# An expert attention stage in another order of work, with part of a split made by GpSimd

### Which function is being tuned?

```python
def expert_step(acc, params):
    qw, qb_, kw, kb_, vw, vb_, ow, ob_, g = params
    q = (x @ qw.T + qb_).reshape(B, S, H, Dh).transpose(0, 2, 1, 3)
    k = (x @ kw.T + kb_).reshape(B, S, H, Dh).transpose(0, 2, 1, 3)
    v = (x @ vw.T + vb_).reshape(B, S, H, Dh).transpose(0, 2, 1, 3)
    scores = jnp.einsum('bhqd,bhkd->bhqk', q, k) * scale
    p = jax.nn.softmax(scores, axis=-1)
    o = jnp.einsum('bhqk,bhkd->bhqd', p, v)
    o = o.transpose(0, 2, 1, 3).reshape(B, S, E) @ ow.T + ob_
    return (acc + o * g[..., None], None)
```

### Which lines change?

The plan becomes one flat list of steps for a round, with TensorE's steps grouped so that steps with the same tile shape stand together: 57 runs of one shape in a round in place of 89. `maxima` and `attend` no longer alternate strictly. Slots are still given out in turn (three), by the new order. The steps that other engines do for a product (`project_taken`, `out_normed`, `max_split` and so on) have places of their own in the list. The four pieces of a projection stand together. ScalarE no longer writes the high part of a projection out of PSUM: it copies PSUM once, to `raw` in SBUF, and GpSimd makes the high part by a copy from `raw` and then the low part by the subtraction as before. A round covers steps of pairs n-1 to n+3, so that there is one more round of set-up. The routing steps are tied to named steps in place of gaps.

```diff
-PLAN = {
-    0: (("values", -1, 13), ("turn_out", -1, 2),),
...
-    38: (("project", 2, 1, 0), ("project", 2, 1, 1),),
-    40: (("project", 2, 1, 2), ("project", 2, 1, 3),),
-    43: (("values", 0, 8), ("project", 2, 2, 0),),
-    44: (("project", 2, 2, 1),),
...
-}
+PLAN = (
+    ("values", 0, 3), ("evacuate", 0, 0),
+    ("maxima", 1, 13), ("attend", 0, 11),
+    ("maxima", 1, 14), ("project", 2, 2, 0), ("project", 2, 2, 1), ("project", 2, 2, 2), ("project", 2, 2, 3),
+    ("attend", 0, 12),
+    ("maxima", 1, 15),
+    ("maxima", 1, 16), ("values", 0, 4), ("project_taken", 2, 2), ("attend", 0, 13), ("values", 0, 5), ("attend", 0, 14),
+    ("attend", 0, 15),
+    ("maxima", 1, 17), ("project_taken", 2, 3), ("project", 2, 3, 0), ("project", 2, 3, 1), ("project", 2, 3, 2),
+    ("project", 2, 3, 3),
+    ("maxima", 1, 18), ("attend", 0, 16), ("attend", 0, 17), ("out_normed", 0, 0), ("values", 0, 6), ("turn_out", 0, 0),
+    ("maxima", 1, 19), ("attend", 0, 18), ("values", 0, 7), ("turn_norm", -1, 1),
+    ("maxima", 1, 20), ("evacuate", 0, 1), ("norm_taken", -1, 1), ("attend", 0, 19),
+    ("maxima", 1, 21), ("values", 0, 8), ("attend", 0, 20),
+    ("maxima", 1, 22), ("values", 0, 9), ("attend", 0, 21),
+    ("maxima", 1, 23), ("project", 3, 0, 0), ("project", 3, 0, 1), ("project", 3, 0, 2), ("project", 3, 0, 3),
+    ("maxima", 1, 24), ("project_taken", 3, 0), ("out_normed", 0, 1), ("attend", 0, 22), ("turn_out", 0, 1),
+    ("maxima", 1, 25), ("attend", 0, 23), ("attend", 0, 24), ("max_split", 1, 0), ("project_v", 1, 1, 0),
+    ("project_v", 1, 1, 1), ("project_v", 1, 1, 2), ("project_v", 1, 1, 3),
+    ("maxima", 1, 26), ("values_taken", 1, 1), ("attend", 0, 25),
+    ("maxima", 1, 27), ("values", 0, 10), ("attend", 0, 26), ("max_taken", 1, 0), ("evacuate", 0, 2),
+    ("maxima", 1, 28), ("row_max", 1, 0), ("values", 0, 11), ("attend", 0, 27),
+    ("maxima", 1, 29), ("out_normed", 0, 2), ("attend", 0, 28), ("turn_out", 0, 2), ("values", 0, 12),
+    ("maxima", 1, 30), ("attend", 0, 29),
+    ("maxima", 1, 31), ("add", -1, 0, 0), ("add", -1, 0, 1), ("add", -1, 0, 2), ("max_split", 1, 1), ("add", -1, 0, 3),
+    ("attend", 0, 30),
+    ("maxima", 2, 0), ("attend", 0, 31), ("values", 0, 13), ("attend", 1, 0), ("added_up", -1, 0),
+    ("maxima", 2, 1), ("values", 0, 14), ("attend", 1, 1),
+    ("maxima", 2, 2), ("project", 3, 1, 0), ("project", 3, 1, 1), ("project", 3, 1, 2), ("project", 3, 1, 3),
+    ("project_taken", 3, 1),
+    ("maxima", 2, 3), ("attend", 1, 2), ("values", 0, 15),
+    ("maxima", 2, 4), ("attend", 1, 3),
+    ("maxima", 2, 5), ("add", -1, 1, 0), ("add", -1, 1, 1), ("added_up", -1, 1), ("add", -1, 1, 2), ("add", -1, 1, 3),
+    ("evacuate", 0, 3), ("attend", 1, 4),
+    ("maxima", 2, 6), ("attend", 1, 5), ("values", 1, 0), ("max_taken", 1, 1), ("row_max", 1, 1),
+    ("maxima", 2, 7), ("attend", 1, 6),
+    ("maxima", 2, 8), ("values_taken", 2, 0), ("project_v", 2, 0, 0), ("project_v", 2, 0, 1), ("project_v", 2, 0, 2),
+    ("project_v", 2, 0, 3),
+    ("maxima", 2, 9), ("attend", 1, 7),
+    ("maxima", 2, 10), ("values", 1, 1), ("turn_norm", 0, 0), ("attend", 1, 8),
+    ("maxima", 2, 11), ("values", 1, 2), ("norm_taken", 0, 0), ("attend", 1, 9),
+    ("maxima", 2, 12), ("attend", 1, 10), ("out_normed", 0, 3), ("turn_out", 0, 3),
+)
...
     steps = []
-    for i in range(STEPS):
-        steps += at.get(2 * i, [])
-        steps += [("maxima", n + 1, i)] * (0 <= n + 1 < PAIRS)
-        steps += at.get(2 * i + 1, [])
-        steps += [("attend", n, i)] * (0 <= n < PAIRS)
+    for kind, ahead, *arg in PLAN:
+        step = (kind, n + ahead, *arg)
+        if 0 <= n + ahead < PAIRS:
+            steps += ROUTE_BEFORE.get(step, []) + [step]
     return steps
...
-ROUNDS = range(-2, PAIRS + 1)
+ROUNDS = range(-3, PAIRS + 1)
...
+SLOT_LIST = [s for n in ROUNDS for s in round_steps(n) if s[0] in ("maxima", "attend")]
+SLOTS = {s: s[2] % 2 if s[:2] == ("maxima", 0) else i % 3 for i, s in enumerate(SLOT_LIST)}
...
             def pair_free(r, kind, m, a):
 
                 before = slot_before(kind, m, a)
-                if kind == "maxima" and m == 1 and a == 1:
+                if (kind, m, a) == ROUTE_OVER:
...
-            def project(r, m, a, i):
-                if i < PIECES - 1:
-                    return
-
+            def project_taken(r, m, a):
                 r.wait(misc_made, misc_count, m, "project", a)
-                if m >= 1:
-
-                    r.wait(qk_moved[a // 2], moved_count, m - 1)
+
+                r.wait(low_ready, lambda m: project_count(m, a) - 2, m)
                 w = a % 2
                 bias = wqk[:, 4 * KC * P + w * KC + a // 2:4 * KC * P + w * KC + a // 2 + 1]
-                nc.scalar.activation(parts[:, a, 0, :], SH, ACT.Identity, bias=bias).then_inc(high_ready, 1)
-                r.wait(low_ready, lambda m: project_count(m, a) - 2, m)
                 nc.scalar.activation(raw[:, a % 2, :], SH, ACT.Identity, bias=bias).then_inc(raw_ready, 1)
...
-            def project(r, m, a, i):
-                if i < PIECES - 1:
-                    return
-
+            def project_taken(r, m, a):
                 r.wait(raw_ready, project_count, m, a)
+                if m >= 1 and a % 2 == 0:
+
+                    r.wait(qk_moved[a // 2], moved_count, m - 1)
+                nc.gpsimd.tensor_copy(parts[:, a, 0, :], raw[:, a % 2, :]).then_inc(high_ready, 1)
+                r.wait(high_ready, project_count, m, a)
                 if m >= 2 and a % 2:
```

More of the change, by code:

```diff
@@ L746, in round_steps @@
-def round_steps(n):
[L750 to L769, removed]
-    steps = []
-    for i in range(STEPS):
-        steps += at.get(2 * i, [])
-        steps += [("maxima", n + 1, i)] * (0 <= n + 1 < PAIRS)
-        steps += at.get(2 * i + 1, [])
-        steps += [("attend", n, i)] * (0 <= n < PAIRS)
+PLAN = (
[41 more added lines that the diff above has]
+)
@@ new lines @@
+ROUTE_BEFORE = {}
+for b, a in enumerate((0, 1, 2, 3)):
+    ROUTE_BEFORE["project", 0, a, 0] = [("route_hidden", None, b)]
+ROUTE_BEFORE["maxima", 0, 0] = [("route_norm", None, None)]
+for b in range(B):
+    ROUTE_BEFORE["maxima", 0, 2 + 2 * b] = [("route_turn", None, b)]
+ROUTE_BEFORE["maxima", 0, 10] = [("route_logits", None, None)]
+for i in range(PICKS):
+    ROUTE_BEFORE["maxima", 0, 12 + 2 * i] = [("route_pick", None, i)]
+for b in range(B // 2):
+    ROUTE_BEFORE["maxima", 0, 24 + b] = [("route_gates", None, 2 * b + i) for i in range(2)]
@@ L776, in round_steps @@
+for j in range(T // 4):
+    ROUTE_BEFORE["maxima", 0, 26 + j] = [("route_bias", None, 2 * j + i) for i in range(2)]
+def round_steps(n):
+    steps = []
+    for kind, ahead, *arg in PLAN:
+        step = (kind, n + ahead, *arg)
+        if 0 <= n + ahead < PAIRS:
+            steps += ROUTE_BEFORE.get(step, []) + [step]
     return steps
-ROUNDS = range(-2, PAIRS + 1)
+ROUNDS = range(-3, PAIRS + 1)
 MISC = ("turn_out", "row_max", "turn_norm", "project", "add", "project_v")
@@ L783 @@
 MISC_AT = {step: i for i, step in enumerate(MISC_LIST)}
-ROUTE_LIST = [s for n in (-2, -1) for s in round_steps(n)
+ROUTE_LIST = [s for n in ROUNDS[:4] for s in round_steps(n)
               if s[0] in ("route_hidden", "route_turn", "route_logits", "route_gates", "route_bias")]
@@ L800, in score_tile @@
     return g, k, p
+SLOT_LIST = [s for n in ROUNDS for s in round_steps(n) if s[0] in ("maxima", "attend")]
+SLOTS = {s: s[2] % 2 if s[:2] == ("maxima", 0) else i % 3 for i, s in enumerate(SLOT_LIST)}
+SLOT_BEFORE, SLOT_LAST = {}, {}
+for s in SLOT_LIST:
+    SLOT_BEFORE[s] = SLOT_LAST.get(SLOTS[s])
+    SLOT_LAST[SLOTS[s]] = s
+ROUTE_OVER = next(s for s in SLOT_LIST if SLOTS[s] == 2)
 def pair_slot(kind, m, a):
-    if kind == "maxima" and m == 0:
-        return a % 2
-    return (2 * STEPS * (m - (kind == "maxima")) + 2 * a + (kind == "attend")) % 3
+    return SLOTS[kind, m, a]
 def slot_before(kind, m, a):
[L812 to L818, removed]
+    return SLOT_BEFORE[kind, m, a]
 class Rounds:
@@ L964, in project, with values_taken, added_up @@
                     move_split(r, m, a // 2)
-            def project_v(r, m, half, i):
-                if i == PIECES - 1 and half == 0 and m % B == 0 and m < PAIRS - B:
+            def values_taken(r, m, half):
+                if half == 0 and m % B == 0 and m < PAIRS - B:
                     r.wait(v_taken, value_count, m, half)
                     load(wv[(m // B + 1) % 2], io["e_v"][m // B + 1], wv_in)
-            def add(r, m, half, i):
-                if i == PIECES - 1 and half == 0 and m % B == 0 and m < PAIRS - B:
-                    r.wait(misc_made, misc_count, m, "add", half)
+            def added_up(r, m, half):
+                if half == 0 and m % B == 0 and m < PAIRS - B:
+                    r.wait(added, value_count, m, half)
                     load(wo[(m // B + 1) % 2], io["e_o"][m // B + 1], wo_in)
@@ L979, in _ @@
                 sp.dma_start(out, src).then_inc(r_loaded, 16)
```

(43 more changed lines are left out.)

### Where does the old version spend its time?

One profiled execution on the slowest core, in us unless ns is written; L12 is line 12 of the kernel. 1 busy time (PEld: TensorE's weight loads), 2 busy tenths in 40 slices (PEclk: granted clock), 3 DMA queues, 4 the chain that ended last, 5 costly groups with the idle time before them and its releaser, 6 DMA issues. The chain is left out here.

```text
span 2596.2 us, 34647 instructions
## 1 busy us (share of the span) xinstructions
PE 2464.1 (95%) x13524; PEld 1204.3 (46%) x13524; DVE 1686.8 (65%) x2271; ACT 1563.5 (60%) x1962; POOL 244.6 (9%) x192
## 2 busy tenths in 40 slices
PE   6977999999999999999999999999999999867999
PEld 3764444444444444444444444444444443346788
DVE  5756666666767666666676677666667677377332
ACT  2421466666666666666666666666666666735543
POOL 2410000000000000000000000000000000003000
PEclk9987799999999999999999999999999999979999
DMA  1005244444343444444433434333443333010000
GB/s 64 1 24 69 37 58 62 58 55 57 59 54 51 68 54 59 54 67 54 53 50 62 55 51 54 59 55 51 54 59 50 51 50 50 2 49 1 1 17 17
DMA packets 71009, 123.04 MB, mean 47 GB/s; under 512 B 15160, under 2 KB 15552, under 8 KB 70464
## 3 DMA queue, kind: packets, MB, share of 16 engines
q1 hardware_dynamic: 70848, 120.83, 32.5%
HBM read 15.92 MB, written 2.10 MB: 7 GB/s over the span
## 5 line engine op out<-in xcount | busy, mean ns | idle before, releaser
L1256 DVE TENSOR_REDUCE experts_nmx<-ps 128x2 f32<-128x1024 f32 x1024 | 1240.2, 1223 | 547.6 <-PE ps L1062 535.5
L1195 ACT ACTIVATE experts_prob<-ps 128x1024 f32<-128x1024 f32 x1024 | 1039.6, 1027 | 536.5 <-PE ps L1074 534.3
L1092 PE MATMUL ps<-experts_prob,experts_vs 128*17 128x512 f32 x4096 | 538.7, 598 | 1.0 <-ACT experts_out_sb L1238 1.0
L1062 PE MATMUL ps<-experts_ks,experts_qs 48*128 48x512 f32 x2048 | 489.6, 474 | 17.7 <-DMA experts_ks<-experts_parts 11.3
L1074 PE MATMUL ps<-experts_qs,experts_ks 50*128 50x512 f32 x2048 | 483.0, 469 | 16.2 <-DVE experts_nmx L1256 14.8
L1074 PEld LDWEIGHTS ps<-experts_qs,experts_ks 50*128 50x128 f32 x2048 | 191.8, 184 | 357.9 <-issue 272.7
L1062 PEld LDWEIGHTS ps<-experts_ks,experts_qs 48*128 48x128 f32 x2048 | 194.4, 187 | 331.4 <-issue 272.9
L1388 POOL TENSOR_TENSOR experts_parts<-experts_raw,experts_parts 128x512 fp32r<-128x512 f32 x128 | 163.6, 1278 | 1818.6 <-ACT experts_raw L1210 1465.0
L1127 PE MATMUL ps<-main_xnT,expert_weights_wqk 128*128 128x256 f32 x1024 | 316.3, 417 | 3.4 <-ACT experts_raw L1210 3.4
L1127 PEld LDWEIGHTS ps<-main_xnT,expert_weights_wqk 128*128 128x128 f32 x1024 | 167.8, 190 | 133.6 <-issue 94.5
L1139 PE MATMUL ps<-expert_weights_wv,main_xnT 128*128 128x256 f32 x512 | 167.4, 431 | 0.0
(11 more groups left out here) (184 smaller groups left out, 1688.3 us busy)
## 6 DMA issues: line engine op xcount, KB each, us to landing
experts_qs<-experts_parts SPq DMA_DIRECT2D x384, 128.0 KB, 4.4
experts_ks<-experts_parts SPq DMA_DIRECT2D x384, 128.0 KB, 6.8
expert_weights_wqk<-in_e_qk SPq DMA_DIRECT2D x8, 514.0 KB, 3.5
experts_qs<-experts_nm SPq DMA_DIRECT2D x256, 8.0 KB
main_x<-in_x SPq DMA_DIRECT2D x4, 512.0 KB, 6.1
expert_weights_wv<-in_e_v SPq DMA_DIRECT2D x8, 256.0 KB, 7.0
expert_weights_wo<-in_e_o SPq DMA_DIRECT2D x8, 256.0 KB, 2.7
out_x<-main_x SPq DMA_DIRECT2D x4, 512.0 KB, 2.6
```

The costliest lines, as they stand in the source:

```text
L1062: last = nc.tensor.matmul(pair_of("maxima", m, a)[:, j, :], qs[m % 2][rows, slot, q * P:(q + 1) * P], ks[m % 2][rows, slot, :], start=True ...
L1092: last = nc.tensor.matmul(OUT[32 * j:32 * j + DH + 1, :], vs[m % 2][:, k, G4 * g + j, :], prob[:, k, j, :], start=k == 0, stop=k == TB - 1)
L1195: nc.scalar.activation(prob[:, k, 2 * p:2 * p + 2, :], pair_of("attend", m, a), ACT.Exp, scale=DH ** -0.5)\
L1256: nc.vector.tensor_reduce(nmx[:, q, :, slot], pair_of("maxima", m, a), AX.X, ALU.max, negate=True)\
```

### How long did it take before?

| what | before |
|---|---|
| time, median of 3 (lowest to highest) | 2601.77 us (2599.84 to 2602.79) |
| the profiled execution's own time | 2597.95 us |
| its span | 2596.2 us |
| mean granted TensorE clock | 0.97 |
| busy: TensorE / VectorE / ScalarE / GpSimd | 2464.1 / 1686.8 / 1563.5 / 244.6 us |
| row maxima on VectorE (line 1256), first to last | 208.3 to 2220.6 us |
| subtraction on GpSimd (line 1388), x128 | 163.6 us, 1278 ns each |
| a projection part's move, `experts_qs` / `experts_ks` | 4.4 / 6.8 us from issue to landing |

### What was predicted before the run?

TensorE's instruction stream was taken to bound the kernel: 2602 us less 190 for fewer shape runs, plus 45 of new waits, is 2457, stated as 2452 us. Range 2408 to 2512 us.

### Did it help?

Run time went up by 32.2%.

The changed kernel takes 3439.59 us (median of 4 runs, 3434.88 to 3445.31) beside 2600.81 us for the kernel before on the same chip: a ratio of 1.322, 95% interval 1.32 to 1.3241. It is slower by 839 us where I had forecast 150 us less.

What follows compares the result with a forecast made beforehand.

Steps and rivals of the forecast that it cites:

- The longer chain to the DMA has a round's slack: Expert stage, GpSimd's added copy before the parts' transfers: claimed to have a round to spare, with no time set down.
- the bound in the old kernel is TensorE's own stream: Expert stage: TensorE's instruction stream sets the pace, as it is busy 417.79 of 420 us.
- a price of some 0.2 us for each run of a tile shape: TensorE in each round: 32 of 89 runs removed at 0.18 to 0.2 us, about 190 us saved in 32 rounds.
- New waits for PSUM slots: TensorE's bursts of pair steps wait for VectorE to free three slots: 1 to 2 us a round, 30 to 65 in all.
- the way to a slower kernel that I named: Some 26 pair bursts each wait 0.3 us more on slots, 7.8 us a round, ending near 2666 us; slower: 0.05.
- ScalarE is relieved of the copy, off the path: Projections: ScalarE loses the 687 ns copy, 88 us in all, off the path; nearly idle GpSimd gains a copy.
- my 2452: Whole kernel: the forecast time in us, stated after a sum of 2457.
- the 45 us that I had set down for waits of another kind: Expert stage: 45 us added to the sum for TensorE's new waits until VectorE frees PSUM pair slots.

### Why was the prediction wrong?

The main cause of the 839 us is the order of transfers in SyncE's program. The new plan puts the twelve transfers of a later pair's projection parts (the high part and the rest of its queries and keys) ahead of the four transfers of the row maxima. The parts must wait until the last `attend` step of the half is done, because they overwrite what it reads; the very next `attend` step needs the maxima. So TensorE stood through most of twelve transfer starts (8.6 us in the stop looked at), four more (2.6 us) and the landing (3.7 us), about twice a round: 60 waits, 899.2 us. With nothing changed but SyncE's order, maxima first, the kernel took 2449.96 us in place of 3439.59; with the parts put ahead of the maxima in the kernel before, once a round, its time rose from 2602.14 to 3189.8 us (one run).

The books: the changed kernel lost 899.2 us in waits for the maxima against the one with the maxima first, and 131.0 us by a lower clock (TensorE's busy time for the same matmuls 2408.3 against 2277.3); it was spared the 46.7 us of waits for weights that the other shows. That makes 983.5 of the 989.6 us between them.

Point by point:

- "The longer chain to the DMA has a round's slack" was the step that failed, and with it a term that the prediction left at nothing: what the new order does to SyncE's program. I looked at when the moved parts are needed, and there the slack is real: with the maxima first the parts still leave only behind the last `attend` step of the half, and TensorE shows a single wait for them in the whole run, 8.2 us, as the changed kernel did. I didn't look at what stands behind them in the same program. SyncE's wait for the parts held back the maxima behind it, 899.2 us in all. The trace of the kernel before already showed how long twelve starts take, 7.7 us:

```profile
1200.55 3.84 SPq L941 DMA_DIRECT2D experts_qs<-experts_parts  x6
1204.43 3.82 SPq L941 DMA_DIRECT2D experts_ks<-experts_parts  x6
```

- That the bound in the old kernel is TensorE's own stream, with a price of some 0.2 us for each run of a tile shape, was right. With SyncE's order mended in two places (maxima first, and the next expert's weights ahead of the parts) the kernel takes 213.7 us less than before (2390.19 against 2603.91), and first to last row maximum goes from 2012.3 us to 1804.8 (206.6 to 2011.4), 6.5 us for each of 32 rounds. The two plans, counted again, have 88 and 57 runs of one shape in a round (I had counted 89); 31 fewer at 0.2 us are 6.2. The Trainium skill, in "TensorEngine Tiling (Array Packing)", Key Properties, says that a change of tiling mode drains the engine. The trace agrees in that a change costs time: in the kernel before, three score steps in one run took 0.91 us up to the next shape, and one alone 0.44.
- New waits for PSUM slots, put at 30 to 65 us, did not come: in both mended kernels TensorE stood 16.2 us for VectorE's reductions (9.7 before `maxima` and 6.5 before `attend` steps), where it had stood 18.5 us in the kernel before (3.7 and 14.8). A likely reason is that the work of other kinds between the runs of two and three score steps gives VectorE the time to catch up; no run tested that. This also rules out the way to a slower kernel that I named, 26 bursts that wait 0.3 us each.
- "ScalarE is relieved of the copy, off the path" holds in the old order, where GpSimd's copy alone gave a ratio of 1.0 (0.9991 to 1.001). In the new order it is wrong: with the maxima first, giving the high part back to ScalarE cost 147 us (2597.29 against 2449.96). ScalarE then waits for a transfer before it can empty the shared PSUM bank, and TensorE waits for the bank: 29 waits, 90.7 us, and 54 us more busy time at a lower clock. The value of the copy isn't the 0.69 us of work that it takes off ScalarE but the wait that it takes off the bank. Maxima first without GpSimd's copy gave only 0.4% against the kernel before.
- That 2449.96 us, with the maxima first, lies 2 us from my 2452 is luck: its 46.7 us of waits for weights happen to equal the 45 us that I had set down for waits of another kind.

### What carries over to other kernels?

When a plan is reordered, walk every engine's program and not only the busiest one's: for each transfer ask what stands ahead of it in the program that starts it, and what that in turn waits for. A transfer that may start only when step n has run must not stand ahead of one that step n+1 needs. And when a second engine takes over a copy, ask which wait moves with it, not only how long the copy is.

### What did the runs show of the hardware?

The cost of a long stop goes on after it. The windows view of the changed kernel, 3 us each around the stop above (granted clock third from the end, before the DMA share and GB/s):

```profile
1584.00:1587.00 3.00, 0.27 (x2) 0.00 (x0) 1.23 (x1) 0.57 (x1) 1.56 (x2) 1.00 0.65 134
1587.00:1590.00 3.00, 0.00 (x0) 0.00 (x0) 0.00 (x0) 0.00 (x0) 0.00 (x0) 0.65 0.92 145
...
1596.00:1599.00 3.00, 0.98 (x4) 0.50 (x4) 0.00 (x0) 0.09 (x1) 0.00 (x0) 0.50 0.09 10
1599.00:1602.00 3.00, 3.00 (x16) 0.98 (x16) 0.00 (x0) 1.85 (x2) 0.00 (x0) 0.58 0.00 0
1602.00:1605.00 3.00, 3.00 (x26) 1.20 (x29) 2.21 (x4) 2.34 (x4) 0.00 (x0) 1.00 0.00 0
```

TensorE went idle at full clock (2.4 GHz), was granted half of it (1.2 GHz) while it stood, and still had half for the first 3.5 us of work, in which eight `values` matmuls took 1.91 us where they take 1.05. In busy time this cost 131 us over 60 stops, 2.2 us each. In the kernel before with the parts put ahead of the maxima it cost 172 us over 31 stops, 5.6 us each, because the half clock stayed longer after a stop. There it stayed for 3.5 to 20 us of work, 11 us in the mean of the twelve stops that ended between 1000 and 2000 us, half of which is 5.5; in the changed kernel it stayed for 3.3 to 6.6 us (fourteen stops, 1500 to 2100 us). After the stop that ended at 1681.71, TensorE was busy without a pause and had its full clock back only 20 us later:

```profile
1682.00:1685.00 3.00, 3.00 (x14) 0.65 (x12) 0.00 (x0) 1.61 (x2) 0.00 (x0) 0.50 0.00 0
...
1700.00:1703.00 3.00, 3.00 (x15) 0.87 (x7) 0.62 (x1) 0.98 (x1) 0.00 (x0) 0.66 0.00 0
1703.00:1706.00 3.00, 3.00 (x16) 1.62 (x14) 2.41 (x2) 1.47 (x3) 0.00 (x0) 1.00 0.00 0
```

Why the full clock came back so much later there is open.

SyncE took 3.81 us to start six 128 KB transfers from SBUF to SBUF and 2.55 us for four of 8 KB, about 0.64 us each for both sizes; now and then a group took longer (4.70 us for six in the stop above). GpSimd's copy of 128x512 from f32 to fp32r took 612 ns, less than the 687 ns of ScalarE's from PSUM.
